# FFN expansion of twelve tiles in seven half products

### What does this kernel compute?

```
# x: 1 x 4096 x 512, float32
xn = rms_norm(x)
q, k, v = silu(xn Wq'), silu(xn Wk'), silu(xn Wv');  g = sigmoid(xn Wg')
o = causal linear attention in blocks (sum of k'v over earlier tokens, masked scores inside) * g
x = layernorm(x + o Wp')
# FFN with ternary weights: codes in {-1, 0, 1} times mean(|W|)
up, gate = x wu', x wg'              # wu, wg: 2048 x 512
x = layernorm(x + (silu(up) * gate) wd')     # wd: 512 x 2048
```

### Which lines change?

Tiles 0 to 3 are expanded whole, as before. Tiles 4 to 15 form six pairs. Up and gate of a pair, for the two halves of the 512 tokens, are made as a two by two block product in seven products of half the contraction length and half the tokens, in place of eight (a scheme of Strassen and Winograd). Operands are code blocks, sums of code blocks (`s_codes`, on GpSimd), halves of y and sums of such halves (`y_t`, DVE, split in a high and a low part by ScalarE and DVE). Products that belong to several results are left in their bank and added to; ScalarE copies the bank in between, and DVE adds the copy to what the other banks hold. ScalarE copies y's transposed columns out of PSUM between the tiles. The contraction now leaves eleven tiles for after the loop, and does two token tiles at once for the last ones.

```diff
-TAIL = 8
+TAIL = 11
+WHOLE = 4
+FFN_PAIRS = (ET - WHOLE) // 2
+CONTRACT_IN = {0: 0, 1: 1, 2: 2, 4: 3, FFN_PAIRS: 4}
...
+    def ffn_banks(s):
+        return state[2 * (s % 2)], state[2 * (s % 2) + 1]
+
+    ffn_bank_x = work[TT - 1]
...
-        for t in range(ET):
-            if t + 2 < ET:
-                pe.wait_ge(h_ready, t + 1)
-                for which in (UP, GATE):
-                    expand(t + 2, which)
-            if t < ET - TAIL:
+        for t in range(WHOLE - 2):
+            pe.wait_ge(h_ready, t + 1)
+            for which in (UP, GATE):
+                expand(t + 2, which)
+
+        def ffn_multiply(s, name, dst, block, other, start=True):
+
+            for n in range(2):
+                for k in range(2):
+                    for part in range(2):
+                        first = n == 0 and k == 0 and part == 0
+                        mm = pe.matmul(dst[:, n * HALF:(n + 1) * HALF], block(WHOLE + 2 * s + n, k), other(part, k),
+                                       start=start and first, stop=k == 1 and part == 1, skip_group_check=True)
+            mm.then_inc(ffn_done[name], 1)
+
+        def code_block(which, half):
+            return lambda t, k: codes[:, which * ET + t, (2 * half + k) * P:(2 * half + k + 1) * P]
+
+        def code_sum(n):
+            return lambda t, k: s_codes[:, n - S1, t - WHOLE, k * P:(k + 1) * P]
+
+        def y_block(half, tokens):
+            return lambda part, k: yT[:, part, 2 * half + k, tokens * HALF:(tokens + 1) * HALF]
+
+        def y_sum(n):
+            return lambda part, k: y_t[:, part, n, k, :]
+
+        def ffn_first(s):
+            y, _ = ffn_banks(s)
+            if s < 2:
+                pe.wait_ge(*((silu_ready, WHOLE - 1) if s == 0 else (h_ready, WHOLE - 1)))
+            else:
+                pe.wait_ge(up1_silu, s - 1)
+            ffn_multiply(s, "P1", y, code_block(UP, 0), y_block(0, 0))
+
+        def ffn_second(s):
+            y, z = ffn_banks(s)
+            if s == 0:
+                pe.wait_ge(y_copied, TT)
+            else:
+                pe.wait_ge(up0_added, s)
+            ffn_multiply(s, "P2", ffn_bank_x, code_block(UP, 1), y_block(1, 0))
+            pe.wait_ge(s_codes_ready, 4 * (s + 1))
+            pe.wait_ge(y_tlo_ready, 1)
+            pe.wait_ge(ffn_kept["P1"], s + 1)
+            ffn_multiply(s, "P6", y, code_sum(S2), y_sum(T2), start=False)
+
+        def ffn_third(s):
+            _, z = ffn_banks(s)
+            pe.wait_ge(y_tlo_ready, 2)
+            if s < 2:
+                pe.wait_ge(*((silu_ready, WHOLE) if s == 0 else (h_ready, WHOLE)))
+            else:
+                pe.wait_ge(gate0_added, s - 1)
+            ffn_multiply(s, "P7", z, code_sum(S3), y_sum(T3))
+
+        def ffn_fourth(s):
+            y, _ = ffn_banks(s)
+            pe.wait_ge(ffn_kept["P6"], s + 1)
+            ffn_multiply(s, "P5", y, code_sum(S1), y_sum(T1), start=False)
+
+        def ffn_fifth(s):
+            y, _ = ffn_banks(s)
+            pe.wait_ge(ffn_kept["P5"], s + 1)
+            ffn_multiply(s, "P3", y, code_sum(S4), y_block(1, 1), start=False)
+
+        def ffn_sixth(s):
+            _, z = ffn_banks(s)
+            pe.wait_ge(gate1_added, s + 1)
+            ffn_multiply(s, "P4", z, code_block(GATE, 1), y_sum(T4), start=False)
+
+        for s in range(FFN_PAIRS + 1):
+            if s < FFN_PAIRS:
+                ffn_first(s)
+            if s:
+                ffn_fourth(s - 1)
+            if s in CONTRACT_IN:
+                t = CONTRACT_IN[s]
                 pe.wait_ge(hlo_ready, t + 1)
                 for tt in range(TT - 1):
                     contract(t, work[tt][:], tt)
-        for tt in range(TT - 1):
-            for t in range(ET - TAIL, ET):
+            if s < FFN_PAIRS:
+                ffn_second(s)
+            if s:
+                ffn_fifth(s - 1)
+            if s < FFN_PAIRS:
+                ffn_third(s)
+            if s:
+                ffn_sixth(s - 1)
+        for tt in range(2):
+            for t in range(ET - TAIL, ET - 2):
                 if tt == 0:
                     pe.wait_ge(hlo_ready, t + 1)
                 contract(t, work[tt][:], tt)
+        for tt in range(2):
+            for t in range(ET - 2, ET):
+                pe.wait_ge(hlo_ready, t + 1)
+                contract(t, work[tt][:], tt)
+        for t in range(ET - TAIL, ET):
+            contract(t, work[2][:], 2)
...
+        def copy_y(tt):
+            act.wait_ge(yTlo_ready, tt + 1)
+            act.activation(y_columns[:, :, tt * P:(tt + 1) * P], work[tt][:].rearrange("p (k t) -> p k t", k=KT), ACT.Copy).then_inc(y_copied, 1)
+
+        def high_y_t(n):
+
+            act.wait_ge(y_combined, 3 + n)
+            act.activation(y_t[:, 0, 2 * n:2 * n + 2], y_t_raw[:, 2 * n:2 * n + 2], ACT.Copy, scale=ROW_SCALE).then_inc(y_thi_ready, 1)
+
         for tt in range(TT):
             norm_y(tt)
             high_y(tt)
+            if tt == TT - 1:
+                copy_y(2)
+            elif tt:
+                copy_y(tt - 1)
+        copy_y(TT - 1)
...
+        silu_whole(0)
+        silu_whole(1)
+        high_whole(0)
+        high_y_t(0)
+        high_whole(1)
+        silu_whole(2)
+        high_y_t(1)
+        high_whole(2)
+        silu_whole(3)
+        high_whole(3)
...
+        def ffn_keep(s, name):
+
+            act.wait_ge(ffn_done[name], s + 1)
+            if name == "P1":
+                dst = of_f1[:]
+                if s:
+                    act.wait_ge(up0_added, s)
+            elif name == "P6":
+                dst = of_f6[:, s % 2]
+                if s > 1:
+                    act.wait_ge(gate0_added, s - 1)
+            else:
+                dst = of_f5[:]
+                if s:
+                    act.wait_ge(gate1_added, s)
+            act.activation(dst, ffn_banks(s)[0][:], ACT.Copy).then_inc(ffn_kept[name], 1)
+
+        def silu_up0(s):
+            act.wait_ge(up0_added, s + 1)
+            u = u_pair[:, s % 2, :, 0:HALF]
+            act.activation(u, u, ACT.Silu, scale=ffn_scale[:, 0:1]).then_inc(up0_silu, 1)
+
+        def silu_up1(s):
+            act.wait_ge(ffn_done["P3"], s + 1)
+            if s > 1:
+                act.wait_ge(h_ready, WHOLE + 2 * (s - 1))
+            act.activation(u_pair[:, s % 2, :, HALF:D], ffn_banks(s)[0][:].rearrange("p (n t) -> p n t", n=2), ACT.Silu,
+                           scale=ffn_scale[:, 0:1]).then_inc(up1_silu, 1)
+
+        def high_pair(s):
+            act.wait_ge(h_ready, WHOLE + 2 * (s + 1))
+            act.activation(hT[:, 0, WHOLE + 2 * s:WHOLE + 2 * s + 2, :], h_pair[:], ACT.Copy).then_inc(hhi_ready, 2)
+
+        for s in range(FFN_PAIRS + 1):
+            if s < FFN_PAIRS:
+                ffn_keep(s, "P1")
+            if s:
+                ffn_keep(s - 1, "P5")
+            if s > 1:
+                high_pair(s - 2)
+            if s < FFN_PAIRS:
+                ffn_keep(s, "P6")
+            if s:
+                silu_up1(s - 1)
+            if s < FFN_PAIRS:
+                silu_up0(s)
+        high_pair(FFN_PAIRS - 1)
...
+        def combine_y(n):
+
+            dve.wait_ge(y_copied, TT)
+            dve.wait_ge(oglo_ready, KT)
+            (b11, b12), (b21, b22) = ([y_columns[:, 2 * half:2 * half + 2, t * HALF:(t + 1) * HALF] for t in range(2)] for half in range(2))
+            t1, t2, t3, t4 = (y_t_raw[:, n] for n in range(4))
+            if n == 0:
+                dve.tensor_tensor(t1, b12, b11, ALU.subtract).then_inc(y_combined, 1)
+                dve.tensor_tensor(t3, b22, b12, ALU.subtract).then_inc(y_combined, 1)
+            elif n == 1:
+                dve.wait_ge(y_combined, 1)
+                dve.tensor_tensor(t2, b22, t1, ALU.subtract).then_inc(y_combined, 1)
+            else:
+                dve.wait_ge(y_combined, 3)
+                dve.tensor_tensor(t4, b21, t2, ALU.subtract).then_inc(y_combined, 1)
+
+        def low_y_t(n):
+            dve.wait_ge(y_thi_ready, n + 1)
+            dve.scalar_tensor_tensor(out=y_t[:, 1, 2 * n:2 * n + 2], in0=y_t_raw[:, 2 * n:2 * n + 2], scalar=ROW_SCALE,
+                                     in1=y_t[:, 0, 2 * n:2 * n + 2], op0=ALU.mult, op1=ALU.subtract).then_inc(y_tlo_ready, 1)
...
+        combine_y(0)
+        dve.wait_ge(scales_ready, 3)
+        hidden_whole(0)
+        combine_y(1)
+        low_whole(0)
+        hidden_whole(1)
+        low_y_t(0)
+        combine_y(2)
+        low_whole(1)
+        hidden_whole(2)
+        low_whole(2)
+        low_y_t(1)
+        hidden_whole(3)
+        low_whole(3)
+
+        def in_two(ap):
+            return ap.rearrange("p (n t) -> p n t", n=2)
+
+        def add_up0(s):
+            if s > 1:
+                dve.wait_ge(h_ready, WHOLE + 2 * (s - 1))
+            dve.wait_ge(ffn_kept["P1"], s + 1)
+            dve.wait_ge(ffn_done["P2"], s + 1)
+            dve.tensor_tensor(u_pair[:, s % 2, :, 0:HALF], in_two(ffn_bank_x[:]), in_two(of_f1[:]), ALU.add).then_inc(up0_added, 1)
+
```

(99 more changed lines are left out.)

### What does the profiler show before the change?

One profiled execution on the slowest core, in us unless ns is written; L12 is line 12 of the kernel. 1 busy time (PEld: TensorE's weight loads), 2 busy tenths in 40 slices (PEclk: granted clock), 3 DMA queues, 4 the chain that ended last, 5 costly groups with the idle time before them and its releaser, 6 DMA issues.

```text
span 395.4 us, 5183 instructions; the slowest of 8 cores (394.4 to 395.4 us)
## 1 busy us (share of the span) xinstructions
PE 388.9 (98%) x1902; PEld 298.0 (75%) x1902; DVE 258.6 (65%) x377; ACT 222.3 (56%) x387; POOL 74.4 (19%) x97
## 2 busy tenths in 40 slices
PE   8999999999999999999999999999999999999995
PEld 7888878888888888888888888889887844444443
DVE  2557994769888886889875669895526432224463
ACT  4579588787777688667569536445212432223300
POOL 1078921303404403134001000000003100000011
PEclk9999999999999999999999999999999999999998
DMA  8999632802665535053080732540000000000011
GB/s 201 276 265 320 216 87 83 254 4 57 220 187 174 161 113 154 2 168 97 2 264 15 232 129 65 154 154 2 0 2 0 2 0 2 1 2 0 0 55 53
DMA packets 12410, 41.24 MB, mean 104 GB/s; under 512 B 1376, under 2 KB 1632, under 8 KB 12256
## 3 DMA queue, kind: packets, MB, share of 16 engines
q1 hardware_dynamic: 12384, 40.90, 34.0%
HBM read 39.85 MB, written 1.05 MB: 103 GB/s over the span
## 4 chain that ended last, share of the span: by engine, by line
PE 91%; DVE 3%; issue 3%; ACT 2%; POOLq 0%; POOL 0%; DVEq 0%; ACTq 0%
PE work L496 43%; PE state L496 21%; PE state L741 14%; PE work L748 5%; PE work L516 3%; PE state L516 3%; PE state L650 1%; DVE kv_parts L1073 1%; ACT t L830 1%; DVE w_t L1123 1%; PE work L714 1%; PE work L557 0%; ACT rows L880 0%; DVE x_raw L1088 0%; PE work L681 0%
## 5 line engine op out<-in xcount | busy, mean ns | idle before, releaser
L496 PE MATMUL state<-kv_parts 128*128 128x512 f32 x336 | 83.2, 391 | 0.0
L496 PEld LDWEIGHTS state<-kv_parts 128*128 128x128 f32 x336 | 62.3, 188 | 12.6
L1073 DVE TENSOR_TENSOR kv_parts<-t,kv_parts 128x512 fp32r<-128x512 f32 x56 | 46.0, 827 | 21.2 <-ACT kv_parts L862 17.5
L741 PE MATMUL state<-yT,codes 128*128 128x512 f16 (+1 forms) x352 | 57.4, 321 | 0.0
L741 PEld LDWEIGHTS state<-yT,codes 128*128 128x128 fp8e4 x352 | 29.2, 98 | 26.3
L855 ACT ACTIVATE t<-t,rest 128x512 f32<-128x512 f32 x33 | 23.8, 720 | 22.4 <-DVE t L1132 22.4
L496 PE MATMUL work<-w_t,x_odd 128*128 128x512 f32 x144 | 35.6, 389 | 0.0
L496 PE MATMUL work<-w_kv,x_even 128*128 128x512 f32 x138 | 33.5, 390 | 0.0
L496 PEld LDWEIGHTS work<-w_t,x_odd 128*128 128x128 f32 x144 | 27.0, 188 | 5.6
L1315 DVE SCALAR_TENSOR_TENSOR h<-silu_u,ffn_scale,state 128x512 f32<-128x512 f32 x16 | 12.0, 747 | 29.5 <-PE state L741 27.5
L496 PEld LDWEIGHTS work<-w_kv,x_even 128*128 128x128 f32 x138 | 25.8, 188 | 5.3
(11 more groups left out here) (165 smaller groups left out, 655.4 us busy)
## 6 DMA issues: line engine op xcount, KB each, us to landing
rows<-x_rows SPq DMA_DIRECT2D x14, 512.0 KB, 8.1
x_raw<-x_pairs SPq DMA_DIRECT2D x12, 512.0 KB, 7.8
stage_r<-w_ffn SPq DMA_DIRECT2D x10, 512.0 KB, 8.4
stage_e<-w_ffn SPq DMA_DIRECT2D x8, 512.0 KB, 6.9
stage_s<-w_ffn SPq DMA_DIRECT2D x8, 512.0 KB, 5.9
late<-w_late SPq DMA_DIRECT2D x6, 512.0 KB, 5.8
stage_c<-w_ffn SPq DMA_DIRECT2D x6, 512.0 KB, 4.6
raw_vk<-w_vk SPq DMA_DIRECT2D x8, 256.0 KB, 7.2
```

Of the source, the lines that this page charges most:

```text
L496: mm = pe.matmul(dst, lhs(a), rhs(b), start=start and n == 0, stop=stop and n == 2, skip_group_check=True)
L741: mm = pe.matmul(dst[:, cols], codes[:, which * ET + t, k * P:(k + 1) * P], yT[:, part, k, cols], start=part == 0 and k == 0, stop=part == ...
L1073: dve.tensor_tensor(parts_of(use, 1), slot32(use)[:, 0:cols], parts_of(use, 0).bitcast(F32), ALU.subtract).then_inc(lo_ready, 1)
```

### What were the times without the change?

| what | value |
|---|---|
| median of 3 runs | 397.02 us (396.99 to 398.73) |
| the profiled execution | 397.12 us, span of its slowest core 395.4 us |
| TensorE busy | 388.9 us (98%) |
| VectorE, ScalarE, GpSimd busy | 258.6 us (65%), 222.3 us (56%), 74.4 us (19%) |
| chain of waits, share of TensorE | 91% |
| expansion matmuls (352) | 57.4 us busy |
| contraction matmuls (128 of 512 or 384 columns) | 27.4 us busy |
| granted TensorE clock, mean | 0.997 to 1.0 |

### What was predicted before the run?

The prediction took TensorE to bound the kernel in the FFN, without idle time between expansions and contractions. Its terms summed as 397.0 - 4.4 + 1.1 + 0.3 = 394.0 us, range 392.0 to 397.5 us.

### What happened to the run time?

New time over old: 0.9907, so faster.

| | before | after |
|---|---|---|
| median | 397.20 us (396.99 to 398.73, 4 runs) | 393.42 us (393.38 to 395.02, 4 runs) |
| ratio of the two | | 0.9907, 95% interval 0.9877 to 0.9936 |
| span of the profiled core | 395.4 us | 391.7 us |
| TensorE busy | 388.9 us | 384.3 us |
| DVE, ScalarE, GpSimd busy | 258.6, 222.3, 74.4 us | 278.3, 235.0, 105.0 us |

The change added work everywhere else: DVE 20 us, ScalarE 13 us, GpSimd 31 us, and 144 more matmuls. Only TensorE's busy time fell, and the time with it. Medians and ratios here leave out executions in which one half of the chip ran at a lower clock.

What follows compares the result with a forecast made beforehand.

Steps and rivals of the forecast that it cites:

- Price of a 256 column matmul: In the pairs' half products on TensorE: estimated at 110 ns each, between 57 and 216 ns, so 37.0 us added.
- The saving: In the FFN expansion on TensorE: 41.4 us of matmuls removed, 37.0 us added, so 4.4 us less.
- No steady wait of TensorE on ScalarE's copies and DVE's additions in the pairs: Per pair, ScalarE needs about 4.4 us and DVE 4.9 us of TensorE's 6 us, so no steady wait was counted.
- GpSimd's sixteen early code sums: Between the scores' end at 276.5 us and y's first mean at 301 us: they take about 19 us and fit.
- The contractions left over as cover for the last pair's chain on DVE and ScalarE: After the last pair: the nine tiles left over cover its hidden chain; no time was added.
- What the entry takes back: Between the attention's projections and the first pair: waits of 1.1 us and 0.3 us given back from the gain.
- ScalarE's copies of y's columns ahead of the last normalization: Ahead of the FFN: two copies of some 0.6 us delay the last token tile's normalization and transposes; 1.1 us added.
- DVE's first y sums ahead of the first hidden tile: At the FFN's start: two sums, about 0.7 us each, delay the first hidden tile and third expansion; 0.3 us added.

### Why the prediction held, and where its terms were off

The kernel went from 397.20 to 393.42 us; the forecast was 394.0 us. The main cause of the gain is the number of columns that TensorE streams in the FFN expansion, the stage that bounds the kernel there. Twelve tiles took 192 matmuls of 512 columns at 216 ns, 41.4 us. Six pairs of seven half products take 336 matmuls of 256 columns in 36.9 us. With one product of each pair made twice the kernel took 5.4 us more, where six times 0.87 us are 5.2 us: TensorE has no slack in the pairs, and columns are paid in full. The new contraction order alone on the old kernel brought no gain (397.02 us, ratio to before 0.9999 to 1.0025).

- Price of a 256 column matmul: estimated at 110 ns, between 57 ns for 128 columns and 216 ns for 512. Measured 109 ns in a product (0.87 us for eight), and 109.8 ns over all 336 (43.36 us of the pairs less 6.46 us of contractions in them), with the last product, which started some 0.2 us late behind an addition of DVE. The saving was forecast at 4.4 us; on the trace it is 4.56 us from the first wide expansion on.
- No steady wait of TensorE on ScalarE's copies and DVE's additions in the pairs: right. ScalarE and DVE had 13 and 20 us more to do, but apart from that last product the only waits of TensorE on them in the FFN lie at its entry (0.5 and 0.2 us). Within the pairs TensorE works on a product in another bank while a bank is copied.
- GpSimd's sixteen early code sums in the gap between the attention's scores and the first mean of y: they fit, over at 297.4 us with the first mean due at 300.8 us. They took 21 us, not 19: some lasted 1.4 to 2.1 us in place of 1.1.
- The contractions left over as cover for the last pair's chain on DVE and ScalarE: right. The last pair's low part was ready at 371.0 us, and TensorE had 36 matmuls of earlier tiles to do from 365.53 us, until about 373.3 us; it never stood.
- What the entry takes back was the mis-sized term, and nearly all of it in one part. ScalarE's copies of y's columns ahead of the last normalization were put at 1.1 us and cost 0.79 us, by the time from the end of the projections to the last tile's transposes: 6.30 us before, 7.09 after, and 6.30 again with the copies moved behind the normalization. DVE's first y sums ahead of the first hidden tile were put at 0.3 us and cost 0.28. The two copies last 0.59 us each, but the next operation starts before one is over, so that each adds 0.49 us to ScalarE's path. And 0.18 us of the first one are absorbed: before the change ScalarE stood 0.93 us for the transposes of the third token tile, which TensorE did late, and 0.75 us for those of the others. With the 0.16 us more that the products saved, this is the 0.5 us by which the gain was forecast too small (3.0 us against 3.49 us on the trace).
- What the prediction did not see is that this loss could not be got back by moving the copies and y sums alone. It read one chain (copy, normalization, transposes, with the y sums as a small tail). A second chain (y sums and whole hidden tiles on DVE, then ScalarE's copy of the first pair's first product) was nearly as long. In the changed kernel that copy ended 0.17 us before TensorE began the product that needs it, and where TensorE does wait for it, it begins 0.15 us after its end. With the copies and the first y sums put later, TensorE lost its two waits and stood 0.81 us for that copy instead, and the time stayed (393.39 us, ratio 0.9928 against 0.9922). Only with that copy also moved ahead of the last whole hidden tile's did 1.07 us come back on the trace, and the kernel took 392.32 us (ratio 0.9885); moved ahead without the late copies it brought nothing (ratio 0.9921).

### What carries over to other kernels?

One level of this scheme, on a stage that TensorE bounds, saves an eighth of the columns, less what the narrower matmul adds (here 109 ns against 108, half of 216). It pays if its additions and copies fit under the products of other banks: here 41.4 us became 36.9 us, and the entry took back 1.07 us. In this kernel the losses lay at the entry and not in the steady part. Before moving one instruction away in such a place, measure the room of the chain that ends next: here the two chains had to be cut together. To learn whether a stage has slack, make one piece of its work twice, and compare what it adds to the time with what it takes in the chain.

### What did the runs show of the hardware?

A two-input DVE operation slows down beside GpSimd. DVE's low part of the gated output reads two SBUF tiles; in the kernel before, where GpSimd was idle, one took

```profile
295.24 0.69 DVE L1281 TENSOR_TENSOR ogT<-t,ogT 128x512 fp32r<-128x512 f32 x1 [0.70 <-ACT ogT L1005]
```

In the changed kernel, beside the code sums (L1691, L1693):

```profile
293.60 0.69 DVE L1459 SCALAR_TENSOR_TENSOR t<-gateT,state 128x512 f32<-128x512 f32 x1 [1.80 <-PE state L514]
294.98 1.49 DVE L1462 TENSOR_TENSOR ogT<-t,ogT 128x512 fp32r<-128x512 f32 x1 [0.70 <-ACT ogT L1111]
```

```profile
294.83 1.10 POOL L1691 TENSOR_TENSOR s_codes<-s_codes,codes 128x512 fp8e4<-128x512 fp8e4 x1
296.01 1.43 POOL L1693 TENSOR_TENSOR s_codes<-codes,s_codes 128x512 fp8e4<-128x512 fp8e4 x1
```

All four of these DVE operations (L1462) took 1.14 to 1.49 us; those with an input in PSUM (L1459) kept their 0.67 to 0.69 us. The last one took 0.80 us more than before, and the GpSimd operation that followed is stretched in turn, from 1.10 to 1.43 us. By the Trainium skill, "SBUF — State Buffer", section "Who interferes with whom", a DVE instruction with two SBUF inputs contends with a GpSimd instruction that reads SBUF, the shared ports are an exclusive lock, and the order of issue decides which of the two is blocked. By that rule only the two-input forms should grow, by up to one GpSimd operation of 1.1 us: the trace agrees (0.45 to 0.80 us more, none for the PSUM form). Here it cost TensorE nothing: the chain's last 42 matmuls up to the end of the projections took 9.58 us before and after.

A row of matmuls with weight loads between them went at 57, 109 and 216 ns for 128, 256 and 512 columns, at a granted clock of 1.0 (2.4 GHz). The loads take 98 ns each in the trace and still do not show in the pace, even at 57 ns from matmul to matmul. The Trainium skill, "TensorE: Matmul & The Clock Gate", section "Back-to-back issue gap", states for the isolated gap of one matmul, at the full clock, the columns over 2.4 GHz plus 2.5 ns, which is 56, 109 and 216 ns: the trace agrees, and for a whole stream. The same section gives about 81 ns for 128 and 131 ns for 512 columns as the sustained pace of a stream with weight loads; this case measured 57 and 216 ns for such streams, and the measurement decides.
